# Products of zeros on TensorE in the setup of a gated delta-rule block

**Profile.** One profiled execution on the slowest core, in us unless ns is written; L12 is line 12 of the kernel. 1 busy time (PEld: TensorE's weight loads), 2 busy tenths in 40 slices (PEclk: granted clock), 3 DMA queues, 4 the chain that ended last, 5 costly groups with the idle time before them and its releaser, 6 DMA issues.

```text
span 1000.0 us, 33088 instructions; the slowest of 8 cores (978.9 to 1000.0 us)
## 1 busy us (share of the span) xinstructions
PE 935.4 (94%) x10772; PEld 682.6 (68%) x10772; DVE 822.8 (82%) x2436; ACT 755.5 (76%) x2394; POOL 377.4 (38%) x634
## 2 busy tenths in 40 slices
PE   5857999999999999999999999999999999999597
PEld 4534777777777677777777777767776777777345
DVE  3678887889999999999999999988989998863332
ACT  2666777888889888888889898978888887755310
POOL 2122233434444535353443444433444452533300
PEclk9966888899999999999999999999999999999799
DMA  5124222223223132323232323232323232124000
GB/s 163 49 58 109 42 83 60 80 44 104 48 46 106 40 107 42 93 59 85 64 85 64 85 64 85 62 87 44 99 53 75 56 81 63 23 35 164 0 0 22
DMA packets 185032, 68.20 MB, mean 68 GB/s; under 512 B 172800, under 2 KB 173312, under 8 KB 184608
## 3 DMA queue, kind: packets, MB, share of 16 engines
q1 hardware_dynamic: 183712, 65.31, 27.3%
q10 hardware_dynamic: 1152, 0.79, 0.3%
HBM read 54.79 MB, written 7.08 MB: 62 GB/s over the span
## 4 chain that ended last, share of the span: by engine, by line
PE 75%; DVE 8%; issue 5%; DMA 5%; ACT 3%; POOL 2%; SPq 0%; DVEq 0%; ACTq 0%; POOLq 0%
PE pb L2238 17%; PE x_ L2413 6%; PE x_ L2425 5%; PE v_ L2296 5%; PE x_ L2389 5%; PE y L2312 5%; PE pb L2261 3%; PE pb L2284 3%; PE j_ L2378 3%; PE q_ L2433 3%; PE q_ L2399 3%; PE j_ L2370 3%; PE j_ L2336 2%; PE j_ L2325 2%; DMA t16t<-t_scratch 2%
## 5 line engine op out<-in xcount | busy, mean ns | idle before, releaser
L1469 DVE SCALAR_TENSOR_TENSOR cv_th<-raw,conv_par,cv_th 128x512 f32<-128x512 f32 x336 | 249.7, 748 | 16.5 <-ACT cv_th L825 15.0
L2238 PE MATMUL pb<-ht,wa 128*128 128x512 f32 (+1 forms) x512 | 247.2, 586 | 4.0 <-ACT vs L871 2.8
L1541 DVE TENSOR_TENSOR tinv<-tinv,solve_tmp 64x15 f32<-64x15 f32 (+7 forms) x480 | 119.6, 249 | 6.3
L2238 PEld LDWEIGHTS pb<-ht,wa 128*128 128x128 f32 x512 | 92.0, 201 | 41.8 <-issue 34.7
L926 ACT ACTIVATE us_end<-x_,sca 128x128 f32<-128x128 f32 x256 | 80.7, 369 | 45.3 <-PE x_ L2413 44.4
L1538 DVE TENSOR_TENSOR solve_tmp<-blocks,tinv 64x15 f32<-64x15 f32 (+7 forms) x480 | 107.3, 223 | 6.4
L1591 DVE SCALAR_TENSOR_TENSOR states<-states,table,x_ 128x128 f32<-128x128 f32 x224 | 67.3, 340 | 40.1 <-PE x_ L2425 38.2
L833 ACT ACTIVATE dec<-gm,table 128x128 f32<-128x128 f32 x256 | 86.8, 403 | 4.1 <-POOL gm L534 3.2
L821 ACT ACTIVATE raw<-pb 128x512 f32<-128x512 f32 x112 | 66.6, 595 | 29.0 <-PE pb L2238 28.5
L825 ACT ACTIVATE cv_th<-pb,conv_par 128x512 f32<-128x512 f32 x112 | 87.7, 783 | 0.5
L582 POOL TENSOR_TENSOR gt<-ob,sg 128x256 f32<-128x256 f32 x64 | 47.7, 745 | 106.8 <-PE v_ L2307 104.5
(11 more groups left out here) (190 smaller groups left out, 2041.3 us busy)
## 6 DMA issues: line engine op xcount, KB each, us to landing
wa<-w_qkv SPq DMA_DIRECT2D x32, 512.0 KB, 6.0
gm<-g_scratch SPq DMA_DIRECT2D x32, 512.0 KB, 4.8
wc<-w_c SPq DMA_DIRECT2D x16, 512.0 KB, 4.1
l_scratch<-lt SPq DMA_DIRECT2D x128, 32.0 KB, 1.7
t16t<-t_scratch SPq DMA_DIRECT2D x32, 128.0 KB, 2.9
minv<-turned SPq DMA_DIRECT2D x128, 32.0 KB, 2.0
blocks<-l_scratch SPq DMA_DIRECT2D x64, 32.0 KB, 2.3
t_scratch<-tinv SPq DMA_DIRECT2D x64, 32.0 KB, 2.0
```

Of the source, the lines that this page charges most:

```text
L1469: dve.scalar_tensor_tensor(out=cv[:, i, :], in0=raw[:, i, TAIL - j:TAIL - j + TOK], scalar=conv_par[:, a.k, i, j:j + 1], in1=cv[:, i, :], ...
L1541: step = dve.tensor_tensor(rest, rest, prod, ALU.add)
L2238: last = mm(PB[i % 2][:, 0:tokens.stop - tokens.start], wa[a.p][:, k, i * P:(i + 1) * P], ht[a.half][:, k, tokens], start=(k == 0), stop=( ...
```

**Old kernel.**

| what | value |
|---|---|
| median of 3 runs | 994.9 us (991.85 to 995.66) |
| the profiled execution, its own time | 1001.53 us |
| its span on the slowest core (core 1) | 1000.0 us |
| spans of the 8 cores | 978.9 to 1000.0 us |
| TensorE matmul busy | 935.4 us (94%) |
| VectorE, ScalarE, GpSimd busy | 822.8, 755.5, 377.4 us (82%, 76%, 38%) |

**Reference program.**

```python
mod = (silu(c) @ wmod).reshape(4, 6, 1, -1)          # sa, ca, ga, sb, cb, gb
h = layernorm(x) * (1 + ca) + sa                     # x: (4, 1024, 256)
qkv = silu(causal_conv1d(h @ W_qkv, conv_w, conv_b)) # 16 key heads, 32 value heads, of 128
beta, g = sigmoid(h @ W_b), -exp(A_log) * softplus(h @ W_a + dt_bias)
# per token and head, q and k normalized:
state = state * exp(g_t)
delta = beta_t * (v_t - k_t @ state)
state = state + outer(k_t, delta)
out_t = q_t @ state
x = x + ga * ((rms(out) * gamma * sigmoid(h @ W_z)) @ W_out)
x = x + gb * ((silu(gate) * up) @ w_down.T)          # gate, up: layernorm(x) * (1 + cb) + sb, @ w_gate_up.T
```

**Patch.** Runs of matmuls of zeros by zeros, 128x128 by 128x256, are written into the PSUM bank `Y[1]` at four places of `head()`: 9 ahead of the modulation (behind a wait for the zeros), 6 ahead of the residual gates, 12 behind `zero_outputs()`, and 12 behind the last query transposes of i1. Nothing reads what they write; in `Y[1]` they are overwritten by the residual gates, or add no value to the zeroed bank.

```diff
+            def occupied(count):
+
+                for _ in range(count):
+                    mm(Y[1][:, 0:2 * P], zeros[:, 0:P], zeros, start=True, stop=True, skip_group_check=True)
+
             def modulation(part):
...
             def head():
 
+                pe.wait_ge(S["bank_zero"], 1)
+                occupied(9)
                 modulation(0)
                 to_channels(0, hn[0], R[0:2])
                 pe.wait_ge(S["ht_ready"], KD)
...
                 gate_inputs()
                 for e in range(0, 2):
                     project(i0, 3, e)
+                occupied(6)
                 residual_gates()
                 modulation(1)
                 k_rows(i0)
...
                 for e in range(0, 2):
                     project(i1, 3, e)
                 zero_outputs()
+                occupied(12)
                 gram(i1, 0)
                 k_rows(i1)
                 gram(i1, 1)
                 q_rows(i1)
+                occupied(12)
                 banks_free()
```

**Effect.** The kernel now needs 0.54% more time.

The changed kernel took 1000.0 us (median of 20 executions, 995.8 to 1007.3) and the kernel before 994.8 us (median of 20, 989.2 to 1005.0). The ratio is 1.0054, with an interval of 1.0029 to 1.0078: slower by about 5.4 us.

A forecast was written before the change was run, and what follows sets the result against it. TensorE, 94% busy over the span but waiting in the setup, was taken as the bound. Delays of +5 less 2 us returned gave about +3 us at 0.81, near zero at full clock; with 0.81 staying, 997 us, range 983 to 1003.

The forecast's parts named there:

- the 0.81 of four cores stays: Four cores at granted clock 0.81 from about 46 to 205 us: likeliest they keep it, about 997 us, within half a per cent.
- without 0.81 the time would be near 982 us: Without the idle-to-dense jump no core falls to 0.81; the slowest ends like the others, about 982 us; faster had chance 0.33.
- the two runs of twelve delay real work and return part of it: Setup: the first's pair ends 4 to 5 us later, i2's projections begin near 73 us; some 2 us return through faster work.
- the forecast's +3: Sum on a core at 0.81: +5 us delay less 2 us returned, about +3 us; near zero at full clock.
- the nine at the start are hidden: Kernel start: they end near 6 us, first real product at 9.04; the small-transfer wait until 20.8 us hides what is won.
- the six mostly fill a gap: Ahead of the residual gates: they take 2.8 us and mostly fill the 2.05 us gap before the decays.

**Why the time was right and the reasons were mostly not.**

The forecast was 997 us and, as likeliest, no change within half a per cent; measured were 1000.0 us, inside its range of 983 to 1003, and 1.0054 times the time before, just past the half per cent. That the number was near is luck: it stood on the low clock staying, and that clock went away, while another loss came that the forecast didn't have.

**The main cause.** The six products ahead of the residual gates made the cores some 5 us later, half of it by a fall of TensorE's clock to 1.2 GHz over the next large products, and they kept away the long stretch at 0.81 that four cores had had; on the recorded comparison the loss weighed more. The six hold back the transposes of the first keys by 1.4 us on the slowest core; ScalarE waits for these (2.5 us on every core, in place of 0.8 to 1.0), VectorE's values come 1.4 us later, and TensorE stands 1.6 us shortly ahead of the next projections (those of the second item). These begin later (by 1.4 us on the slowest core, 0.7 on the average of eight), and on seven of eight cores the clock has fallen to half (1.2 GHz) by then: they take 9.7 us in place of 7.5 on the slowest core, from their start to the zeroing of the output banks. 2,000 real matmul instructions into the program the cores stood at 223.6 us on average, against 218.4 us for the four cores of before that had no stretch at 0.81. Against this loss of 5 us stands that none of the cores had the long stretch at 0.81, which had cost four cores of before 15 us each. Both effects hang on the six. With them taken out of the change, all eight cores projected in 6.9 to 7.6 us, six fell to 0.81, and the cores without it averaged 984.8 us; with the six in and the nine at the start out, five projected at half clock, none fell to 0.81, and the average was 990.3 us on the same chip. The kernel before averaged 986.9 us there, so that the cost to such cores is 3 to 6 us.

**That the 0.81 of four cores stays: missed.** The forecast took it as likeliest that the granted clock of 0.81, which four cores of the kernel before held from 46 to 205 us, stays or moves ahead. In the changed kernel's 20 executions none of 160 cores had a mean clock that low. This too hangs on the six: with them left out, six of eight cores fell to 0.81 at 45.8 to 46.8 us, and with the nine left out, none. With the standing still ahead of the projections filled by five more products, the projections ran at full speed, and 0.81 returned on four cores within 5.4 us. So what kept it away early on was, as far as the profiles show, that the projections were slow, and not that TensorE was kept busy. Slow projections didn't keep it away for good: with the nine and the six alone it came on four cores at 95 to 96 us.

**That without 0.81 the time would be near 982 us: missed.** It was the strongest case against the forecast, and the 0.81 did stay away. But the cores without it ended at 990.0 us on average, not at 979 to 986 us as in the profile before, and the time is that of the slowest of eight, which in the changed kernel's executions ended at 994 to 1006 us.

**That the two runs of twelve delay real work and return part of it: near on the times, mis-sized in its effect on the end.** The value transposes of the second item were expected to begin near 70 us and the next projections near 73, in 7.5 us; they began at 69.5 and 72.5 us and took 7.52 us on core 1. But of the 5.5 us by which the transposes were late, 3.6 us were there ahead of the first twelve (the output banks were zeroed from 52.9 us in place of 49.3). With both twelves alone in the kernel, cores at 0.81 ended 3.3 us later (1002.8 against 999.5 us), as the forecast's +3, and cores at full clock were at 984.0 against 983.7 us, which are ten cores and six. The changed kernel has only the second kind, so this term was worth nearly nothing, as far as so few cores show.

**That the nine at the start are hidden: right.** They took 7.2 us, the first real product began at 10.0 us in place of 9.0, and the gate inputs at 23.5 us in place of 23.8 on the slowest core. The reason given, the wait for the last small transfer until 20.8 us, held in part: ScalarE still waited 4.25 us for it, until 20.1 us, but TensorE, with no gap that shows from 16.1 us to the gate inputs, had no wait for it left.

**That the six mostly fill a gap: the step that failed.** The forecast set their 2.8 us against the 2.05 us gap ahead of the decays. That gap did shrink to 0.33 us and the decays were no later. But the six also stand ahead of the key transposes, which had a gap of 0.74 us only and began 1.38 us later; ScalarE and VectorE handed that on, and it came back to TensorE as a new gap of 1.56 us closer to dense work. The forecast had neither this delay nor the half clock behind it. The Trainium skill ("TensorE: Matmul & The Clock Gate", section "HAM oscillation — how this bites in real kernels") tells of waits between bursts after which the next burst starts cold. The trace agrees on seven of eight cores, with a granted clock of 0.62 between 40 and 45 us on core 0; the eighth had the same gap and kept full clock.

**What stays open.** Why the change was slower by 0.54% on the chip of the recorded comparison, and not on one where 90 of 136 cores of the kernel before had the low mean clock (ratio 0.9895 for the change again, from three executions). The natural reading is the balance: each core spared 0.81 saves some 15 us, each core loses 3 to 6, and the slowest of eight decides. The executions in which no core had the low mean clock are too few to settle it: two of the kernel before took 991.6 and 1002.3 us, and one of the change without the six 987.2 us, while the 20 of the change took 995.8 to 1007.3 us. And of the kernel before on the first chip only the profiled execution has clocks, so how many of its cores were at 0.81 in the timed ones is argued, not shown. Nor is it known by what way the six cost cores time whose projections kept full speed (221.6 against 218.5 us at 2,000 instructions, seven cores and eight), nor why a core with the same gaps falls to half clock in one execution and not in another.

**What to carry to other kernels.**

Filling a wait on TensorE is free only if what stands between the filler and the wait is needed by nobody soon. Here the key transposes stood in between, other engines waited for them, and a new wait grew further on. Look for where the standing still now ends, since the cost is in what follows it: a 1.6 us gap shortly ahead of eight large products cost more than the 2.05 us gap ahead of short ones. And compare cores of like clock before comparing kernels; a change that alters which cores are slowed can have one sign on one chip and the other on the next.

**What the runs showed of the hardware that was not expected.**

- The 0.81 (0.8125) is an episode of nearly fixed length: in the profiled executions one early episode lasted 157 to 163 us from its first to its last stretch at 0.81, whether it began at 46, 73 or 96 us, and on core 1 of the kernel before it ended while TensorE was 100% busy. On 34 cores it began 4 to 7 us behind the start of full-speed projections, and on ten others at 73 us or at 92 to 96 us, eight of which had full-speed projections too. Stretches of that core at the episode's beginning and end (us, then busy time and instructions of TensorE, its weight loads, VectorE, ScalarE and GpSimd, granted clock, DMA share, GB/s):

```profile
45.00:46.00 1.00, 1.00 (x4) 0.52 (x3) 0.83 (x2) 0.55 (x2) 0.00 (x0) 1.00 0.90 131
46.00:47.00 1.00, 1.00 (x3) 0.26 (x2) 0.96 (x2) 0.82 (x2) 0.00 (x0) 0.87 0.79 240
...
204.00:205.00 1.00, 1.00 (x6) 0.84 (x5) 0.96 (x4) 0.50 (x2) 0.75 (x2) 0.81 0.00 0
205.00:206.00 1.00, 1.00 (x4) 0.47 (x3) 1.00 (x4) 0.00 (x0) 1.00 (x3) 0.92 0.00 0
```

- It comes to neighbouring cores in pairs: 0 and 1, and 4 and 5, in the kernel before, with 2, 3, 6 and 7 untouched; 6 and 7 alone in the change run again; three or four pairs in the two runs of twelve alone, without the six, and in either twelve alone.

The Trainium skill ("TensorE: Matmul & The Clock Gate", section "Seeing it yourself") describes a peak-current limit that takes a whole die to 13/16 once three of its cores run dense matmuls and holds it while the load lasts. The level and the link to dense work agree with these traces. The extent and the end do not: in the kernel before it held two cores of each die for some 160 us, with all eight at dense work for longer, and in the recorded comparison none of the changed kernel's 160 cores had the low mean clock. There the measurement decides.

- The records give a clock of 1.00 from the first product of the kernel before, but four 128x128 transposes took 1.06 to 1.09 us until about 21 us and 0.63 us later: what was granted at the very start can't be read from the clock row alone there.
